# Two Fourier layers on one core: tables loaded beside the first pass, norm inputs on three engines, and block-wise waits

## The edit

- The stage that loads the tables is gone. Pool issues the same loads inside the first pass, the row table first; TensorE waits for that one before its first product, and for the others before the first turn.
- The last image's turns use the two banks of the row products in every other step, four in all instead of two.
- In the norm stage ScalarE makes two of VectorE's three groups of `mixed_in`, in 32 instructions (one per image), from a second signal on `rstd_ready`.
- The first piece of layer 1's weights goes to the buffer that the norm stage's own weights don't use, and the norm stage no longer waits for either piece: the mixing stage does.
- Pool instead of SyncE stores the planes; the product for the second norm comes before the last two plane products; ScalarE takes the last two planes after the square root, and VectorE scales five images where it scaled four.
- In the mixing stage TensorE waits for the clearing of one block instead of all four.

```diff
--- before.py
+++ after.py
@@ -70,19 +70,7 @@
-def load_constants(nc, pairs):
-
-    with Memory(nc) as m:
-        landed = m.sem("constants_landed")
-        with nc.Block() as block:
-            @block.sync
-            def _(sp):
-                for dst, src in pairs:
-                    sp.dma_start(dst, src).then_inc(landed, 16)
-                sp.wait_ge(landed, 16 * len(pairs))
-
-
-def pass_1(nc, B, x, modes, lent, gram, rows_dft, cols_dft, eye):
+def pass_1(nc, B, x, modes, lent, gram, constants, rows_dft, cols_dft, eye):
...
@@ -119,6 +109,14 @@
+        def turn_bank(b, s, i):
+
+            if b is LAST and s % 2:
+                return row_ps[i][:, :, :].rearrange("p w c -> p (w c)").rearrange("p (c n) -> p c n", n=P)
+            return turn_ps[i][:, :, :]
+
+        LAST = B - 1
+
         def images(eng, image):
...
@@ -237,7 +235,7 @@
                 nc.vector.tensor_copy(turned[:, :, c:c + TURN_C],
-                                      turn_ps[1][:, :, :].rearrange("p c n -> p n c")).then_inc(turn_taken[1], 1)
+                                      turn_bank(b, s, 1).rearrange("p c n -> p n c")).then_inc(turn_taken[1], 1)
@@ -281,9 +279,15 @@
             for s in range(TURN_STEPS):
-                take_turn(B - 1, s)
+                take_turn(LAST, s)
             take_columns(B - 1)
             take_modes(B - 1, True)
+
+        @block.gpsimd
+        def _(pool):
+            for n, (dst, src) in enumerate(constants):
+                pool.dma_start(dst, src).then_inc(constants_landed if n else rows_dft_landed, 16)
+            pool.wait_ge(constants_landed, 16 * (len(constants) - 1))
@@ -322,10 +326,11 @@
                     pe.wait_ge(modes_taken, 2 * b + 2)
+                    pe.wait_ge(constants_landed, 16 * (len(constants) - 1))
                 for i in range(2):
-                    pe.wait_ge(turn_taken[i], b * TURN_STEPS + s + 1)
+                    pe.wait_ge(turn_taken[i], b * TURN_STEPS + s + (0 if b is LAST and s >= 1 else 1))
                     for c in range(TURN_C):
-                        last = nc.tensor.transpose(turn_ps[i][:, c, :],
+                        last = nc.tensor.transpose(turn_bank(b, s, i)[:, c, :],
                                                    rows[parity][:, (2 * s + i) * TURN_C + c, :], eye[:, :])
@@ -365,9 +370,10 @@
             pe.sem_inc(turn_ready, 2 * TURN_STEPS)
+            pe.wait_ge(rows_dft_landed, 16)
             images(pe, image)
             for s in range(TURN_STEPS):
-                turn(B - 1, 1, s)
+                turn(LAST, 1, s)
             for i in range(2):
@@ -385,7 +391,7 @@
-def norm_0(nc, B, gram, apply, planes_d, x1, fw, fw_first, fw_second, w):
+def norm_0(nc, B, gram, apply, planes_d, x1, fw, fw_first, fw_second, landed, w):
...
@@ -482,8 +488,7 @@
             src = x1[q * C:(q + 1) * C, :, 0:KH, r if d == 0 else 1 - r, 0:K0].rearrange("p b k y -> p k y b")
-            scale = (minus_rstd if (d, r) == (1, 0) else rstd)[q * C:(q + 1) * C, :]
-            return dst, src, scale
+            return dst, src, (minus_rstd if (d, r) == (1, 0) else rstd)[q * C:(q + 1) * C, :]
@@ -496,23 +501,13 @@
             for f in range(2):
-                sp.dma_start(fw_slot(fw_second, f), fw_chunk(fw[f], f * (K1 - KC) * 2 * K1, 1)).then_inc(fw_landed, 16)
+                sp.dma_start(fw_slot(fw_second, f), fw_chunk(fw[f], f * (K1 - KC) * 2 * K1, 0)).then_inc(landed[0], 16)
             sp.wait_ge(mix_ready, BANKS)
             for f in range(2):
-                sp.dma_start(fw_slot(fw_first, f), fw_chunk(fw[f], f * (K1 - KC) * 2 * K1, 0)).then_inc(fw_landed, 16)
-
-            for g in range(2):
-                for first, row, plane in ((0, 0, g), (1, K0, g + 1)):
-                    sp.wait_ge(plane_split, 2 * (plane + 1))
-                    for part in range(2):
-                        sp.dma_start(planes_d[:, :, part, g, row:row + K0 - first, :].rearrange("b y k c -> b y (k c)"),
-                                     plane_parts[:, plane, part, first:, :].rearrange("p k c -> p (k c)"),
-                                     ).then_inc(planes_stored, 16)
-
-            for i in range(2):
-                sp.wait_ge(x1_ready[i], B // 2)
+                sp.dma_start(fw_slot(fw_first, f), fw_chunk(fw[f], f * (K1 - KC) * 2 * K1, 1)).then_inc(landed[1], 16)
+            sp.wait_ge(x1_ready[0], 5)
+            sp.wait_ge(x1_ready[1], B - 5)
             sp.wait_ge(planes_stored, 16 * 8)
-            sp.wait_ge(fw_landed, 64)
@@ -538,6 +533,14 @@
                 nc.gpsimd.tensor_tensor(low, planes[t % 2][:, :, :], high, ALU.subtract).then_inc(plane_split, 1)
+                plane = t // 2
+                if t % 2 == 1:
+                    pool.wait_ge(plane_split, t + 1)
+                    for first, row, g in {0: ((0, 0, 0),), 1: ((1, K0, 0), (0, 0, 1)), 2: ((1, K0, 1),)}[plane]:
+                        for part in range(2):
+                            pool.dma_start(planes_d[:, :, part, g, row:row + K0 - first, :].rearrange("b y k c -> b y (k c)"),
+                                           plane_parts[:, plane, part, first:, :].rearrange("p k c -> p (k c)"),
+                                           ).then_inc(planes_stored, 16)
@@ -545,8 +548,10 @@
                 if n == 1:
+                    for t in range(4, 6):
+                        take_plane(t)
                     act.wait_ge(centered, 1)
-                    for b in range(1, B, 2):
+                    for b in range(5, B):
                         v = x1[:, b, :, :, :].rearrange("p x r y -> p (x r y)")
@@ -556,6 +561,13 @@
                 high(1)
+                for n, (d, r) in enumerate(((0, 1), (1, 0))):
+                    act.wait_ge(rstd_ready, n + 1)
+                    for q in range(2):
+                        dst, src, scale = input_modes(d, r, q)
+                        for b in range(B):
+                            nc.scalar.activation(dst[:, :, :, b], src[:, :, :, b], ACT.Copy,
+                                                 scale=scale[:, b:b + 1]).then_inc(input_act, 1)
                 act.wait_ge(input_ready, 1)
@@ -563,13 +575,16 @@
                         high(t + 2)
-                for t in range(6):
+                def take_plane(t):
                     act.wait_ge(plane_ready, t + 1)
...
                                              scale=-1.0 if t >= 4 else 1.0).then_inc(plane_taken, 1)
+
+                for t in range(4):
+                    take_plane(t)
@@ -612,6 +627,7 @@
             step(nc.vector.tensor_scalar(minus_rstd[:, :], rstd[:, :], -1.0, None, ALU.mult))
+            dve.sem_inc(rstd_ready, 1)
             for b in range(B):
@@ -628,14 +644,14 @@
-            for d, r in ((0, 0), (0, 1), (1, 0)):
-                for q in range(2):
-                    dst, src, scale = input_modes(d, r, q)
-                    for k in range(KH):
-                        ins = nc.vector.tensor_tensor(dst[:, k], src[:, k], scale.unsqueeze(1).to_broadcast([C, K0, B]),
-                                                      ALU.mult)
+            for q in range(2):
+                dst, src, scale = input_modes(0, 0, q)
+                for k in range(KH):
+                    ins = nc.vector.tensor_tensor(dst[:, k], src[:, k], scale.unsqueeze(1).to_broadcast([C, K0, B]),
+                                                  ALU.mult)
             step(ins)
             dve.wait_ge(input_pool, K0)
+            dve.wait_ge(input_act, 2 * 2 * B)
             dve.wait_ge(const_ready, 1)
@@ -700,7 +716,7 @@
             dve.wait_ge(centered, 1)
-            for b in range(0, B, 2):
+            for b in range(5):
                 v = x1[:, b, :, :, :].rearrange("p x r y -> p (x r y)")
@@ -766,6 +782,10 @@
                 plane, q = divmod(t, 2)
+                if t == 4:
+                    pe.wait_ge(sums_ready, 5)
+                    nc.tensor.matmul(ps_small[:, 0:2 * B], w["pair_mean"][:, :], sums[:, :, :].rearrange("p s b -> p (s b)"),
+                                     start=True, stop=True).then_inc(means_ready, 1)
                 if t >= 2:
@@ -775,9 +795,6 @@
                 last.then_inc(plane_ready, 1)
-            pe.wait_ge(sums_ready, 5)
-            nc.tensor.matmul(ps_small[:, 0:2 * B], w["pair_mean"][:, :], sums[:, :, :].rearrange("p s b -> p (s b)"),
-                             start=True, stop=True).then_inc(means_ready, 1)
@@ -814,7 +831,7 @@
-def mix_project(nc, B, x1, fw, weights, planes_1, w):
+def mix_project(nc, B, x1, fw, weights, landed, planes_1, w):
...
@@ -933,8 +950,6 @@
         def _(sp):
-            for n in range(SL):
-                sp.sem_inc(landed[n], 32)
             for step in range(STEPS + 8):
@@ -955,7 +970,7 @@
                 place(i)
-                nc.gpsimd.memset(blocks[i][0:C, 1, :, :, :], 0.0).then_inc(zeroed, 1)
+                nc.gpsimd.memset(blocks[i][0:C, 1, :, :, :], 0.0).then_inc(zeroed_pool, 1)
             for slot in range(KC, K1):
```

(23 more changed lines are left out.)

## The computation

```python
def _gn(v, G=32, eps=1e-5):                    # mean and variance over h, w and a pair of channels
    ...
# layer 0: 16 x 16 modes, spectral part plus a 64 x 64 skip product
x_ft = jnp.fft.rfftn(x, axes=(-3, -2))
out_trunc = jnp.einsum('bxyi,xyio->bxyo', x_ft[..., :16, :16, :], w)
out_ft = out_ft.at[..., :16, :16, :].set(out_trunc)
return jnp.fft.irfftn(out_ft, s=spatial, axes=(-3, -2)) + x @ skip_kernel + skip_bias
# layer 1: 32 x 32 modes at both ends of one axis
blk1, blk2 = _complex_matmul_2d(a, fw1), _complex_matmul_2d(a, fw2)
out = irfft2(out_ft) / scale_bwd
return jax.nn.relu(out @ W + b + out)
# the program
x = x + _L0_conv_ref(_gn(x), L0_conv_conv, L0_conv_skip_kernel, L0_conv_skip_bias)
x = x + _L1_conv_ref(_gn(x), L1_conv_fw1, L1_conv_fw2, L1_conv_W, L1_conv_b)
```

## Baseline

| | |
|---|---|
| time, median of 3 runs | 2027.1 us (2022.14 to 2029.2) |
| the profiled execution's own time | 2027.07 us |
| its span | 2025.2 us |
| TensorE busy | 1790.8 us, 88% |
| VectorE busy | 1401.0 us, 69% |
| ScalarE busy | 1125.1 us, 56% |
| Pool busy | 293.1 us, 14% |
| DMA, mean over the span | 265 GB/s |

### One profiled run, no edit

How to read it: one execution, slowest core, us unless ns; L and a number is a source line. 1 busy time by engine, 2 the same in 40 slices (tenths; PEclk the granted TensorE clock), 3 DMA queues, 4 the chain that set the end, 5 groups by cost and what they waited for, 6 DMA issues and landing times.

```text
span 2025.2 us, 56232 instructions
## 1 busy us (share of the span) xinstructions
PE 1790.8 (88%) x23806; PEld 1387.8 (69%) x23806; DVE 1401.0 (69%) x2062; ACT 1125.1 (56%) x1841; POOL 293.1 (14%) x548
## 2 busy tenths in 40 slices
PE   5898998998495888885599999999999999999998
PEld 3555665655264777774478878878788787888787
DVE  5886887886635222223678878878788787888787
ACT  5765766665122112112467766667666666677665
POOL 0000000000303000003223040050500504104000
PEclk9998999999655989987799999999999999999999
DMA  8887887883697999994388788888987889878986
GB/s 306 312 290 250 287 292 251 292 290 118 83 165 161 248 258 269 243 240 141 98 298 290 301 314 305 275 304 310 324 311 261 310 307 334 292 276 313 316 322 235
DMA packets 192164, 536.25 MB, mean 265 GB/s; under 512 B 47346, under 2 KB 122610, under 8 KB 156146
## 3 DMA queue, kind: packets, MB, share of 16 engines
q1 hardware_dynamic: 152210, 456.07, 67.4%
q0 software_dynamic: 5376, 43.07, 7.3%
q10 hardware_dynamic: 34336, 33.56, 6.4%
HBM read 355.37 MB, written 144.77 MB: 247 GB/s over the span
## 4 chain that ended last, share of the span: by engine, by line
PE 43%; DMA 9%; DVE 1%; POOL 0%; issue 0%; DVEq 0%; POOLq 0%
PE ps_y L1440 14%; PE ps_xt L1387 10%; PE ps_wave L1426 9%; DMA x_in<-in_x 8%; PE ps_col L1407 5%; PE ps_y L1430 5%; DVE by_channel L808 1%; DVE low_tile L1330 0%; DMA tile<-high_tile 0%; DMA planes_in<-planes 0%; POOL tile L1257 0%; POOL planes_in L1245 0%; DVE by_channel L809 0%; DVE y_out L1359 0%; POOL low_tile L1257 0%
## 5 line engine op out<-in xcount | busy, mean ns | idle before, releaser
L1289 ACT ACTIVATE x_turned<-ps_xt 128x512 f16<-128x512 f32 x512 | 305.6, 597 | 323.7 <-PE ps_xt L1387 323.7
L1440 PE MATMUL ps_y<-apply,x_turned 128*128 128x128 f16 x6144 | 427.9, 219 | 0.0
L1440 PEld LDWEIGHTS ps_y<-apply,x_turned 128*128 128x128 f16 x6144 | 377.2, 98 | 64.5 <-issue 0.6
L1338 DVE TENSOR_TENSOR x_turned<-ps_xt,x_turned 128x512 f16<-128x512 f32 x512 | 351.3, 686 | 98.2 <-ACT x_turned L1289 98.2
L1359 DVE SCALAR_TENSOR_TENSOR y_out<-ps_y,relu 128x512 f32<-128x512 f32 x512 | 351.3, 686 | 21.3 <-PE ps_y L1440 2.8
L223 DVE TENSOR_TENSOR parts<-stage,parts 128x1024 f16<-128x1024 f32 x256 | 301.8, 1220 | 74.0 <-ACT parts L150 74.0
L1387 PE MATMUL ps_xt<-c_eye,x_in 128*128 128x128 f32 x2048 | 311.2, 275 | 14.2 <-DMA x_in<-in_x 14.2
L1299 ACT ACTIVATE relu<-ps_wave 128x512 f32<-128x512 f32 x512 | 303.0, 592 | 14.4 <-PE ps_wave L1426 14.4
L150 ACT ACTIVATE parts<-stage 128x1024 f16<-128x1024 f32 x256 | 254.3, 1048 | 21.8 <-PE gram_ps L315 17.8
L299 PE MATMUL row_ps<-parts,c_rows_dft 128*64 128x512 f16 x1536 | 203.3, 391 | 65.0 <-DVE parts L223 65.0
L1330 DVE SCALAR_TENSOR_TENSOR low_tile<-ps_col,high_tile 128x512 f16<-128x512 f32 x248 | 171.1, 691 | 92.0 <-ACT high_tile L1282 92.0
(11 more groups left out here) (134 smaller groups left out, 1653.5 us busy)
## 6 DMA issues: line engine op xcount, KB each, us to landing
stage<-in_x SPq DMA_DIRECT2D x256, 512.0 KB, 4.9
x_in<-in_x SPq DMA_DIRECT2D x128, 1024.0 KB, 11.1
out_y<-y_out SPq DMA_DIRECT2D x128, 1024.0 KB, 7.0
fw<-in_fw SPq DMA_DIRECT2D x18, 2048.0 KB, 19.5
fw<-in_fw ACTq DMA_DIRECT2D x14, 2048.0 KB, 20.3
tile<-high_tile POOLq DMA_DIRECT2D x48, 240.0 KB, 13.7
planes_in<-planes POOLq DMA_DIRECT2D x8, 1040.0 KB, 20.0
fw<-in_conv SPq DMA_DIRECT2D x8, 1024.0 KB, 15.1
```

The costliest lines, as they stand in the source:

```text
L1289: nc.scalar.activation(turned[u % 2][:, 0, :, :], ps_turn[u % 2][:, :, :], ACT.Copy).then_inc(turn_high, 1)
L1338: nc.vector.tensor_tensor(v[:, 1, :, :], ps_turn[u % 2][:, :, :], v[:, 0, :, :], ALU.subtract).then_inc(turn_split, 1)
L1440: mm = nc.tensor.matmul(ps_y[u % 2][:, :, 2 * k:2 * k + 2], turned[u % 2][:, p, k, :], apply[:, bass.ds(b, 1), q, :, :].rearrange("p o c w ...
```

## Timing with the edit

New time over old: 0.9843, so faster.

The changed kernel takes 1996.55 us (median, 1994.47 to 1998.11) against 2027.27 us for the kernel before (2022.14 to 2029.2): a ratio of 0.9843, 95% interval 0.9822 to 0.9863, or about 31 us less. The profiled execution has a span of 1993.5 us against 2025.2 us.

A forecast was written before the change was run, and what follows sets the result against it. Start, last turns and norm stage were taken to stand alone on the path, unoverlapped, with later stages following and loads bounding the mixing stage: 9.5 + 2 + 9 + 4.5 = 25 us, 2027.1 - 25 = 2002 us, range 1994 to 2013.

The forecast's parts named there:

- The start, 9.5 us off: First pass: x load leaves at about 1.5 us instead of 11.02 us, x mostly hiding the row table; 9.5 us off.
- The last turns, 2 us off: Last image's turns: TensorE waits 0.35 us a step for a bank; four banks remove most in eight steps, 2 us off.
- The inputs, 10.5 us sooner: Norm stage: two of VectorE's three input groups move to idle ScalarE, so the first mode product starts 10.5 us sooner.
- The end of the norm stage, 1.5 us lost: Norm stage's end hangs on plane stores; later last planes, stored by Pool, cost 1.5 us, leaving 9 us off the stage.
- The mixing stage, 4.5 us off: Mixing stage: waits by block let the fourth block's product release the next weight load 4.5 us sooner; loads bound the stage.
- The way to a slower kernel: Pool's stores land behind spectral weights, its table loads delay the first pass: 2025 us; chances same 0.05, slower 0.02.

## Afterwards

### Why the prediction was right, and where its sum was off

The direction, the mechanism and the range held: 2002 us was predicted with a range of 1994 to 2013 us, and 1996.55 us was measured. The main cause of the outcome is that the change shortens three stretches that nothing overlapped, and all that follows moves along: 9.7 us at the start (the first TensorE product at 9.16 us instead of 18.83 us), 4.0 us in the last turns and 9.1 us ahead of the norm stage's first mode product, 22.8 of about 31 us. With each put back alone its own stretch grew again by 9.5, 4.0 and 9.05 us, and the kernel took 2007.9, 2004.1 and 2007.2 us. The change of the inputs alone, made in the kernel before, took it from 2026.1 to 2017.1 us.

**The start, 9.5 us off: right.** x hides the row table: TensorE's first product waits for VectorE, and from that product to the last turns it takes 473.8 us after and 473.9 us before (472.0 to 476.9 us over all kernels measured, which share this stretch).

**The last turns, 2 us off: half of what it was.** The wait was read from TensorE's matmul row, 0.35 us. But the profile's ends of matmuls are modelled, and here reach 0.23 us into the wait. The weight loads of the same steps show more of it; this row of the kernel before stands beside the one used:

```profile
502.11 0.86 PEld L328 LDWEIGHTS turn_ps<-c_eye,rows 128*128 128x128 f32 x8 [0.58 <-DVE rows_turned L239]
```

The waits in the weight loads' rows, 0.20 to 0.58 us, add up to 3.9 us over the eight steps, and 3.96 us was measured with two banks put back. The distance from start to start says the same: 1.34 to 1.44 us a step before, 0.87 us after.

**The inputs, 10.5 us sooner: 9.1 us.** The forecast names one price, 4.59 us for the last of three groups, and doesn't say how 10.5 us comes of moving two; two of that price are 9.2 us, and two thirds of all three (16.15 us) would be 10.8. The group that stays is the slow one: 6.95 us, beside Pool's copies. With these copies moved behind the inputs it took 5.21 us, and the product came another 1.8 us sooner. What left VectorE is in effect two groups of 4.6 us, 9.2 us.

**The end of the norm stage, 1.5 us lost: the wrong sign.** It became 1.3 us shorter, so the norm stage as a whole gave 10.3 us where 9 was forecast. The forecast put two things into one number, the later planes and the stores by Pool, and they have opposite signs. The stores gain: by Pool the late ones land in 6.9 us, by SyncE in 10.5 us, and with SyncE's stores put back the stage was 1.3 us longer in all. The new order costs: the moments' product makes TensorE wait 3.48 us ahead of the last two planes, and these end the stage. With all six planes ahead of it the stage ended 6.0 us sooner and the kernel took 1990.6 us. So the late planes do end the stage, as foreseen, but at a price of 6.0 us where 1.5 us had been given. About 2 us of the wait come from the two changes together: with SyncE's stores TensorE waits only 1.42 us for the moments, because no subtraction on Pool then runs beside VectorE's small instructions (0.36 us instead of 2.43 us). That the stage no longer waits for the weights changed nothing that can be seen: with that wait put back it took 0.35 us more, within the 0.6 us by which equal stretches differ.

**The mixing stage, 4.5 us off: about 2.4 us.** The first weight load does leave 4.2 us sooner (4.7 us in the profiled pair). But the second leaves only 1.7 us sooner, and the stage is 2.4 us shorter (means of 9 kernels that wait for one block and 3 that wait for four; the ranges of the stage overlap, and the profiled pair alone shows 5.1 us). Ahead of the second load TensorE waits 3.84 us for a bank that VectorE frees behind the projection table; where that wait was taken away it stopped for 2.76 us with nothing named, then ran at a granted clock of 0.52 of the full one, and the stage was no shorter. The step that failed is that the whole lead of the first load was carried to the end because "loads bound that stage". Loads do hold TensorE up there, in the changed kernel for 18.6 us in seven waits between 640 and 900 us, but the lead of the first load is not the lead of the stream. A delay of 9 us at the first load and 7 us at the second made the stage 8 us longer; as it held up TensorE's own work just as much, it doesn't tell the two apart.

**The total.** 25 us was the forecast; the parts as measured are 9.7 + 4.0 + 9.1 + 1.3 + 2.4 = 26.5 us; the runs say 31 us (28 to 36 us by the interval, and 25 to 37 us in a second comparison, with 0.9846). In the profiled pair 2.5 us of the lead come from the last pass, which the change doesn't touch and whose length varies from 1074.3 to 1080.9 us between kernels that share it. In a second profile of the changed kernel the lead up to the last pass was 24.7 us, not 29.2 us. The few microseconds between 26.5 and 31 are not explained by any part, and lie at the edge of what these runs resolve. That the forecast sum came within 1.5 us of the parts' sum is partly luck: 2.0 us too little for the turns and 2.8 us for the end of the norm stage stand against 1.4 us too much for the inputs and 2.1 us for the mixing stage.

The way to a slower kernel, Pool's stores and table loads getting in the way, didn't come: Pool's stores land faster than SyncE's did.

### What to carry to other kernels

Look for stretches that no other work of the kernel overlaps, and take off what starts them late: such gains add and reach the end. Read a TensorE wait from its weight loads or from start to start, not from the modelled ends of matmuls, and price the work that stays on an engine by its own row, not by its fastest twin. When a stage ends on a chain of stores, put nothing into the chain that produces them: here a product for another chain, moved between the planes, cost 6 us, part of it because that other chain was itself held up by the new work on Pool.

### What was not expected of the hardware

VectorE and Pool slow each other down when both work on SBUF, the memory on the chip that they share. VectorE's group of 16 takes 4.59 us alone, 6.95 us beside Pool's copies of 3.11 us, and when Pool copies later it takes 5.21 us; the copies then run beside other VectorE work and take 4.57 us. Two tiny instructions (64x8), 0.36 us in the kernel before, take 2.43 us where they begin just after the first of two Pool subtractions of 128x512, and end 0.2 us after the second. A third, a product of a 128x8 tile with itself, took 1.77 us instead of 0.17 us beside such a subtraction, in the kernel with all planes first. ScalarE, reading the same tile as VectorE, slowed nothing down: with ScalarE making no inputs the same group took about 6.96 us. The Trainium skill has this under "SBUF — State Buffer", "Who interferes with whom": VectorE shares one pair of SBUF ports with Pool, as an exclusive lock; a VectorE instruction with two SBUF inputs contends with a Pool instruction that reads SBUF, and copies and `tensor_scalar` can contend too, when they run in a two-port mode. These rows agree in kind: the group of 16 and the product of the 128x8 tile had two SBUF inputs, and the two tiny instructions are `tensor_scalar`, though no row shows in which mode they ran. The group of 16 lost less to the copies (1.7 us, 6.95 less 5.21) than these took (3.1 us).

The same 240 KB stores land in 6.9 us from Pool's queue and in 10.5 us from SyncE's, on which 4 MB of weights were issued ahead of them. Whether the order on the queue is the cause wasn't tried.
